# Two buffers for the spread edge attributes, and another place for the score sums in a graph-network kernel

## The diff under test

The buffer `awk` of spread attributes becomes two, used in turn, so the spread of chunk q waits for the sums of chunk q-2, not q-1. On ScalarE the spreads of chunks 0 and 1 stand before the evictions of chunk 1, spread 2 and the split of scores 0 come after that chunk's fifth batch, and spreads 3 to 6 come after the second and sixth batches of chunks 2 and 3. On VectorE sums 0, 1 and 3 and masks 0, 1, 2 and 4 stand sooner among the rings, as does `es_low(0)` by one ring.

```diff
-        awk = cut(adj32, 27456, 4 * P).rearrange("p (k e) -> p k e", e=P)
+        awk = [cut(adj32, 27456 + 512 * i, 4 * P).rearrange("p (k e) -> p k e", e=P) for i in range(2)]
...
                 def spread_att(q):
                     act.wait_ge(aw_in[q % 2], 16 * (q // 2 + 1))
-                    if q:
-                        act.wait_ge(prod_ready, 2 * q)
-                    A.activation(awk[0:PA, :, :], aw[q % 2][0:PA, :].rearrange("p (e k) -> p k e", k=4), ACT.Copy).then_inc(awk_ready, 1)
+                    if q >= 2:
+                        act.wait_ge(prod_ready, 2 * (q - 1))
+                    A.activation(awk[q % 2][0:PA, :, :], aw[q % 2][0:PA, :].rearrange("p (e k) -> p k e", k=4), ACT.Copy).then_inc(awk_ready, 1)
...
                 act.wait_ge(sel_used, 2 * PIECES)
+                spread_att(0)
+                spread_att(1)
                 for k in range(NBAT):
                     keep_windows(1, k)
-                    if k == 2:
-                        spread_att(0)
-                es_high(0, S_ES / S_TAB)
+                    if k == 4:
+                        es_high(0, S_ES / S_TAB)
+                        spread_att(2)
                 for q in range(2, CH):
...
                         if k == 0:
                             lin_out(0, q - 2)
-                        if q == 2 and k == 0:
-                            spread_att(1)
                         if q == 2 and k == 3:
                             es_high(1, S_ES / S_TAB)
-                            spread_att(2)
-                        if q == 3 and k == 1:
-                            spread_att(3)
-                        if q == 3 and k >= 4:
-                            spread_att(k)
+                        if q < 4 and k in (1, 5):
+                            spread_att(2 * q + k // 4 - 1)
...
                 ring(1, 0)
                 ring(1, 1)
                 ring(1, 2)
+                es_mask(0)
+                es_sum(0)
                 ring(1, 3)
                 ring(1, 4)
-                es_mask(0)
-                es_sum(0)
+                es_mask(1)
                 ring(1, 5)
-                es_mask(1)
                 ring(1, 6)
+                es_low(0)
                 ring(2, 0)
-                es_low(0)
+                es_sum(1)
+                es_mask(2)
                 ring(2, 1)
                 dve.wait_ge(bc_in, 16)
                 scale_out(0)
                 ring(2, 2)
                 chunk_stats(0, 0)
-                es_sum(1)
-                es_mask(2)
                 ring(2, 3)
                 es_low(1)
                 ring(2, 4)
...
                 ring(3, 0)
+                es_sum(3)
+                es_mask(4)
                 ring(3, 1)
                 es_low(2)
                 scale_out(1)
                 ring(3, 2)
                 chunk_stats(0, 1)
-                es_sum(3)
-                es_mask(4)
                 ring(3, 3)
```

More of the change, by code:

```diff
@@ L1299, in es_sum @@
                         V.tensor_tensor(prod[0:PA, :, :, :], md[0:PA, :, :].unsqueeze(1).broadcast_to((PA, 2, WD, P)),
-                                        awk[0:PA, 2 * i:2 * i + 2, :].unsqueeze(2).broadcast_to((PA, 2, WD, P)), ALU.mult).then_inc(prod_ready, 1)
+                                        awk[q % 2][0:PA, 2 * i:2 * i + 2, :].unsqueeze(2).broadcast_to((PA, 2, WD, P)), ALU.mult).then_inc(prod_ready, 1)
                         dve.wait_ge(prod_ready, 2 * q + i + 1)
```

## The program it belongs to

```python
deg  = segment_sum(ones, col);  dinv = where(deg > 0, deg ** -0.5, 0)
norm = dinv[row] * dinv[col]
for l in range(5):
    edge_fea = concatenate([attr[:, 3:] @ ew1[l], attr[:, 0:3] @ ew2[l]], -1)
    agg = segment_sum(norm[:, None] * (h[row] + edge_fea), col)   # 3125 x 256
    h = relu(concatenate([h, agg], 1) @ mlp_w[l] + mlp_b[l])
    h = batch_norm(h);  h = relu(h) if l < 4 else h
```

## The kernel as it stood

| | |
|---|---|
| time, median of 3 (lowest to highest) | 1728.37 us (1726.88 to 1729.31) |
| the profiled execution's own time; its span | 1727.29 us; 1725.2 us |
| busy TensorE, VectorE, ScalarE, GpSimd | 1592.5, 837.6, 417.1, 75.9 us |
| granted TensorE clock, mean over the span | 0.949 |
| TensorE busy in 196 to 230, 230 to 262, 262 to 296, 330 to 362 us | 27.88 of 34, 27.01 of 32, 20.35 of 34, 32.00 of 32 us |

### Profiler output for the unedited kernel

One profiled execution on the slowest core, in us unless ns is written; L12 is line 12 of the kernel. 1 busy time (PEld: TensorE's weight loads), 2 busy tenths in 40 slices (PEclk: granted clock), 3 DMA queues, 4 the chain that ended last, 5 costly groups with the idle time before them and its releaser, 6 DMA issues.

```text
span 1725.2 us, 23515 instructions
## 1 busy us (share of the span) xinstructions
PE 1592.5 (92%) x9935; PEld 938.1 (54%) x9935; DVE 837.6 (49%) x1687; ACT 417.1 (24%) x876; POOL 75.9 (4%) x109
## 2 busy tenths in 40 slices
PE   4788776998999899989998999789999999999997
PEld 4586543665555555555555555445555555555554
DVE  7797677556677862153215311564432223444332
ACT  2501333444200320042104100542221111222111
POOL 1000120000000000000000000000001111000000
PEclk8856987999999999999999999899999999999999
DMA  6752142457044207432443347746444444476710
GB/s 166 290 201 85 46 142 81 133 180 223 22 160 147 86 30 250 142 125 75 150 147 109 112 134 149 164 88 134 140 137 147 147 146 143 129 135 136 153 44 23
DMA packets 352023, 226.48 MB, mean 131 GB/s; under 512 B 175048, under 2 KB 348283, under 8 KB 350116
## 3 DMA queue, kind: packets, MB, share of 16 engines
q1 hardware_dynamic: 350900, 222.47, 44.0%
q0 software_dynamic: 1008, 2.41, 0.5%
HBM read 150.13 MB, written 34.16 MB: 107 GB/s over the span
## 4 chain that ended last, share of the span: by engine, by line
PE 81%; DVE 12%; ACT 3%; issue 2%; DMA 1%; POOL 0%; SPq 0%; DVEq 0%; ACTq 0%
PE ps L1611 64%; PE ps L1628 5%; PE ps L1595 4%; PE ps L1899 4%; PE ps L1756 4%; DVE adj L1264 1%; DVE adj L1299 1%; DVE adj L1285 1%; DVE adj L1281 1%; DVE adj L1274 1%; DVE adj L1302 1%; ACT adj L914 1%; DVE adj L1040 1%; ACT adj L924 1%; DVE adj L1100 1%
## 5 line engine op out<-in xcount | busy, mean ns | idle before, releaser
L1611 PE MATMUL ps<-adj,work 128*128 128x448 f16 x4802 | 961.5, 356 | 10.6 <-DMA adj<-adj 6.0
L1611 PEld LDWEIGHTS ps<-adj,work 128*128 128x128 f16 x4802 | 472.6, 99 | 423.5 <-issue 10.6
L1611 PE MATMUL ps<-adj 128*128 128x448 f16 x1372 | 262.2, 352 | 0.0
L1611 PEld LDWEIGHTS ps<-adj 128*128 128x128 f16 x1372 | 134.1, 98 | 123.4 <-issue 0.4
L1040 DVE TENSOR_TENSOR adj<-ps,adj 128x448 f32<-128x448 f32 x70 | 43.5, 621 | 318.2 <-PE ps L1611 318.1
L755 ACT ACTIVATE adj<-adj,fcol 128x448 f32<-128x448 f32 x70 | 46.3, 667 | 471.5 <-DVE adj L1043 471.5
L982 DVE SCALAR_TENSOR_TENSOR work<-ps,work 128x448 f16<-128x448 f32 (+2 forms) x70 | 41.2, 628 | 232.8 <-ACT work L958 231.2
L821 ACT ACTIVATE adj<-ps 128x400 f16<-128x400 f32 x196 | 93.2, 502 | 189.7 <-PE ps L1756 189.7
L1264 DVE TENSOR_TENSOR adj<-adj 128x2048 f16<-128x2048 f16 x98 | 103.7, 1105 | 52.0 <-PE ps L1756 51.6
L1756 PE MATMUL ps<-adj 128*128 128x100 f16 x784 | 96.6, 270 | 32.8 <-DVE adj L1264 26.1
L1595 PE MATMUL ps<-adj,work 128*128 128x256 f16 (+1 forms) x732 | 96.5, 290 | 17.8 <-DVE work L1026 16.6
(11 more groups left out here) (171 smaller groups left out, 991.0 us busy)
## 6 DMA issues: line engine op xcount, KB each, us to landing
adj<-adj_dram SPq DMA_DIRECT2D x42, 2800.0 KB, 10.0
adj_dram<-adj SPq DMA_DIRECT2D x7, 2800.0 KB, 10.1
adj<-slo_row SPq DMA_DIRECT2D x13, 1024.0 KB, 4.9
att_table<-adj SPq DMA_DIRECT2D x2, 3328.0 KB, 20.7
adj<-in_x SPq DMA_DIRECT2D x8, 640.0 KB, 8.4
adj<-in_L_gnn_mlp_w SPq DMA_DIRECT2D x10, 256.0 KB, 6.5
key_table<-adj SPq DMA_DIRECT2D x1, 1664.0 KB
dnv_table<-adj SPq DMA_DIRECT2D x1, 1664.0 KB
```

What stands on the lines that cost most here:

```text
L1611: last = T.matmul(acc[g % 2][h], part[:, a, b, h * P:(h + 1) * P], slot(g)[:, b, :], start=(b == 0 and a == 0), stop=ends)
```

## Measured

The edit saved 1.7% of the run time.

The changed kernel takes 1698.35 us (median of 4 runs, 1697.44 to 1699.65) against 1727.62 us of the kernel before (4 runs, 1726.59 to 1729.31): 29.3 us less, ratio 0.983 with a 95% interval of 0.9813 to 0.9847. The profiled execution took 1699.21 us, its span is 1696.8 us. Lines of the file after stand three lower than before: TensorE's window matmuls are L1753, its products L1608, the rings L1261, a sum's products L1296; the spread is L829 in both.

The account below looks back on a forecast made before the run. The prediction took TensorE's waits in chunks 0 to 3 of the first layer, 28.6 us in its five longest, as the bound; walking the new orders gave 28 us less, some 5 by the clock: 1700 us, range 1693 to 1711.

Parts of the forecast that it names:

- What bounds the stage: Chunks 0 to 3, first layer: TensorE's five longest waits, for score rows, rings and ScalarE, are 28.6 us.
- The serial chain behind the 8.70: VectorE idled 7.96 us for a spread behind window evictions, ran sum and mask in 5.7, then made TensorE's awaited ring.
- With two buffers the spreads stand ready before their sums: First layer: two buffers let attribute spreads finish before VectorE's sums need them; the 8.70 us wait goes.
- Sum 0 sooner, the score rows of chunk 0 placed near 186 us and not 193: Sum 0 starts at about 162.5 us, once gathered weights land; the 5.96 us wait falls to under 1.
- Each of chunks 1 and 2 keeps two waits of 1 to 2 us: TensorE, chunks 1 and 2: two waits of 1 to 2 us each remain, since a sum still precedes one ring.
- A wait of about 6 us stays where the scaling of chunk 2 stands behind sums 5 and 6: About 6 us stays where 4.18 stood, but TensorE's window batch of 298.34 comes at about 270.
- 28 us as the sum: Total gain from walking the new orders at the rows' durations, some 5 us of it from the clock.
- Some 5 us by the clock: Of the 28 us, some 5 are TensorE matmuls no longer run at the lower clock after a wait.
- The gain holds to the end: Behind chunks 0 to 3 TensorE is busy throughout, so the gain should hold to the kernel's end.
- The way to slower, moved sums starving TensorE anew at about 6.5 us each: Sums moved ahead of three rings cost about 5 us plus 1.5 low clock each, old waits kept: 1748 us; slower 0.03.

## Looking back

### Why the prediction was right, and where it was wrong

The time fell by 29.3 us, from 1727.62 to 1698.35 (1700 forecast), because TensorE no longer stands idle for so long in chunks 0 to 3 of the first layer. Over the same 710 matmuls its idle time fell from 35.1 to 11.8 us, and its busy time by a further 6.2, at a granted clock of 0.96 instead of 0.86. The main cause is the place of the spreads, ScalarE's copies of a chunk's attributes, which that chunk's score sum on VectorE reads. With the spreads placed sooner, in two buffers, and VectorE's order left as it was, the kernel took 1710.54 us, 17.9 less than before; moving the sums sooner among the rings (VectorE's one-hot inputs to TensorE's window batches) brought the other 12.2. Point by point:

- **What bounds the stage: right.** The forecast named five waits of TensorE, together 28.6 us: 5.96 for score rows, 4.73, 4.99 and 8.70 for rings, 4.18 for ScalarE. At these places the kernel after waits 0.69, 1.70, 0, 1.70 and 5.41, together 9.5. The list was not whole, as the point on the sum below shows.
- **The serial chain behind the 8.70: right.** Before, a spread stood on ScalarE behind evictions of windows whose rings VectorE had made only after the previous sum; VectorE's next sum waited 7.96 us for that spread, and the ring that TensorE awaited stood behind this sum. With the spreads placed sooner and VectorE's order left as it was, VectorE no longer waited for them, and the wait of 8.70 us was 2.09.
- **"With two buffers the spreads stand ready before their sums": they did, but the cause it names is wrong.** With a single buffer, each spread one turn later and VectorE's new order, the kernel took 1698.85 us, the same as with two. What counts is where the spreads stand among the evictions; a sum's last read of the buffer is over long enough before the next sum begins (in that run spread 5 began 2.1 us after the last read of sum 4 and ended 2.8 before sum 5). The forecast did not ask whether the old buffer could be refilled in time.
- **Sum 0 sooner, the score rows of chunk 0 placed near 186 us and not 193: right.** TensorE went on at 186.19. With only this part undone (sum 0, the first two masks and the split of scores 0 at their old places) the kernel took 1708.75 us, 10.4 more than after: waits of 1.91 and 6.02 us were back, and TensorE was busy 3.9 us longer for the same matmuls at a lower granted clock.
- **"Each of chunks 1 and 2 keeps two waits of 1 to 2 us": half right.** Chunk 2 kept 1.62 and 1.70; chunk 1 kept one of 1.70, and the other was 0.18.
- **A wait of about 6 us stays where the scaling of chunk 2 stands behind sums 5 and 6: right in kind, a little long.** It is 5.41, and the window batch behind it came at 268.84 us, 29.5 sooner than before, where 28 were forecast.
- **28 us as the sum: right in total, but its written terms come to less.** By the forecast's words some 10 to 15 of the 28.6 us were to stay (under 1, four waits of 1 to 2, one of about 6). So 14 to 19 would go, or 19 to 24 with the 5 by the clock. The 28 came from where the forecast's walk of the new orders put the late window batch, and that walk is not written out. The runs show what the list left out: waits of 1.91 for ring (1,5), 3.11 for ring (4,0), 0.87 for ScalarE and 0.53 for ring (2,3), together 6.4 us before and 0.4 after.
- **Some 5 us by the clock: right.** It was 6.2. The Trainium skill, in "TensorE: Matmul & The Clock Gate", Part 1, says that the array's clock has two levels set by recent activity, 2.4 and 1.2 GHz. The rows agree: four products of 448 columns took 0.94 us at the one level, and 1.67 soon after a wait.
- **The gain holds to the end: right.** It was 29.5 at the start of the second message-passing layer and 29.3 between the medians.
- **The way to slower, moved sums starving TensorE anew at about 6.5 us each: did not happen.** With sums 1 and 3 put back the kernel took 1701.4 us, so moving them gained 3.0. A small part of it did show: with the sums moved a new wait of 1.62 us for ScalarE stood at the scaling of chunk 1, which was 0.24 with them put back.

### What to carry to other kernels

When an engine waits in program order, look at what stands ahead of the instruction that releases it: here a copy of 1.1 us on ScalarE stood behind a batch of evictions, VectorE's sum waited for it, and TensorE stood 8.70 us for the ring behind that sum; with the copies placed sooner and VectorE's order as before, 2.09 were left. Before adding a buffer, compare the last read of the old one with the next use: if the copy fits between, its place is what has to change. Here one buffer gave 1698.85 us and two gave 1698.35, both with VectorE's new order. The Trainium skill, in "Perfetto Trace Analysis", section Optimization Strategy, advises to find the gaps on the engine in question, see which instruction releases each, and make that start sooner; this case agrees, as 23.3 of the 29.3 us were gaps taken from TensorE. List every gap of the stretch and not only the longest: here four that were not listed gave 6.0 us.

### What the runs showed of the hardware that was not expected

Waits of TensorE shorter than 2 us were sometimes followed by the lower clock and sometimes not. In the kernel after, two waits of 1.70 us for a ring were followed by different clocks; its timeline of TensorE behind the first:

```profile
211.32 0.54 PE L1753 MATMUL ps<-adj 128*128 128x100 f16 x4 [1.70 <-DVE adj L1261]
211.68 0.94 PE L1608 MATMUL ps<-adj,work 128*128 128x448 f16 x4
212.45 0.53 PE L1753 MATMUL ps<-adj 128*128 128x100 f16 x4
212.80 1.67 PE L1608 MATMUL ps<-adj,work 128*128 128x448 f16 x4
```

And behind the second, where every product stayed at 0.94:

```profile
247.47 0.54 PE L1753 MATMUL ps<-adj 128*128 128x100 f16 x4 [1.70 <-DVE adj L1261]
247.83 0.94 PE L1608 MATMUL ps<-adj,work 128*128 128x448 f16 x4
248.61 0.53 PE L1753 MATMUL ps<-adj 128*128 128x100 f16 x4
248.96 0.94 PE L1608 MATMUL ps<-adj,work 128*128 128x448 f16 x4
```

The granted clock was 0.79 from 211 to 219 us and 1.00 from 247 to 257. So a forecast that counts only the length of a short wait can come out too small. What decides between the two was not tested, nor whether the wait alone brings the lower clock.
